# A Flamingo block with Wc and down products on fp32 operands, ScalarE table sets loaded by hand, and new instruction orders

### What does this kernel compute?

```python
x = x + tanh(g_xattn[0]) * L0_xattn(layernorm(x), ctx)   # 4 key groups; ends in out @ Wc.T + bc, Wc [256, 256]
x = x + tanh(g_ffn[0]) * L0_ffn(layernorm(x))            # below
x = x + tanh(g_xattn[1]) * L1_xattn(layernorm(x), ctx)   # 8 key groups, no product behind it
x = x + tanh(g_ffn[1]) * L1_ffn(layernorm(x))            # 8 experts, 2 of them weighed in by token, and a shared one

def L0_ffn(x):                       # x [tokens, 256]
    h = silu(x @ w_gate) * (x @ w_up)        # [tokens, 1024]
    h = keep_the_2_largest_of_every_4(h)     # by absolute value
    return h @ w_down                        # [1024, 256]
# L1_ffn: per expert silu(x @ w1.T) * (x @ w3.T), weighed, @ w2.T; weights from sqrt(softplus(x @ gate_w.T)), top 2
```

### What does the change do?

Four things: Wc and the down weights stay fp32 tiles (`wc_f`, `down_f`), loaded into place, and their left operands are plain fp32 copies of the PSUM banks (`at_f`, `ht_f`), so that no hi and lo parts are made for these products; each is one fp32 matmul per 128 rows instead of three fp32r ones. The table sets of ScalarE are loaded by `preload_act_table_set` ahead of the waits. The load of w13 waits for the landed w_down instead of its split. The merge orders of all four engines are new.

```diff
 ORDER = {
-    "PE": ("001001000110000011101011011001010100110011111010001001110110010000000100101110001110001101011101"
+    "PE": ("000000001000101101110101110110100101001111101000111000000100000100000101101010101110111011111101"
...
-    "Pool": ("vc01vuvkuuukkkv0ukvu1vlklk01kk1001"),
+    "Pool": ("v0vvku1vcukkuu0kkkl10lkvkvk10101"),
-    "DVE": ("00010111001k0100001011111w0000000001101011110100101000001001011010111111101110000010011111000011"
+    "DVE": ("0000110001k00001011111111000000001010111011010r0010000010010111111111101001000000001011011001111"
...
-    "Act": ("00i1kwg1u01u0u00000u01110111u10u1000101101100110010101100000100100111101111101010101110010100011"
+    "Act": ("0gk01i0uu00100100u0u1101111100100101110010100010010100101000010111111101100010000100111110110110"
...
-        down_hi = sb("down_hi", [P, I0 // P, D], F32R)
-        down_lo = sb("down_lo", [P, I0 // P, D], F32R)
-        wc_hi = sb("wc_hi", [P, KT, D], F32R)
-        wc_lo = sb("wc_lo", [P, KT, D], F32R)
+        down_f = sb("down_f", [P, I0 // P, D])
+        wc_f = sb("wc_f", [P, KT, D])
...
+        ht_f = [pt[b][:, 4:6, :].rearrange("p g (k t) -> p (g k) t", t=P) for b in range(B)]
+        at_f = [pt[b][:, 6, 0:D].rearrange("p (k t) -> p k t", k=KT) for b in range(B)]
...
# GpSimd
-                pool.wait_ge(S["c_down_lo"], 2)
+                pool.wait_ge(S["ld_down1"], 16)
                 pool.dma_start(w13_r[:, :, 0:2 * I1], ...)
...
-                    pool.tensor_tensor(down_lo[:, r, :], down_raw[part], down_hi[:, r, :].bitcast(F32), ALU.subtract)
# ScalarE
+            loaded = [None]
+            def table(wanted):
+                if is_other_set(loaded, wanted):
+                    act.preload_act_table_set(wanted)
+                    loaded.append(wanted)
+            table("exp_and_others")            # at the start, and again ahead of Tanh if another one is loaded
...
-                act.activation(wc_hi[:, :, :], wc_raw, ACT.Copy)
-                    act.activation(down_hi[:, r, :], down_raw[part], ACT.Copy)
...
+                    table(("exp_and_others", "natural_log_exp_and_others")[L])
                     act.wait_ge(q["score"], scores_before(L) + g + 1)
                     act.activation(pt[b][:, g, :], ..., ACT.Exp, ...)
...
-                act.activation(at_hi[b][:, :, :], bk[2]..., ACT.Copy)
+                act.activation(at_f[b], bk[2]..., ACT.Copy)
...
+                    table("silu_and_others")
                     act.wait_ge(q["gate"], c + 1)
                     act.wait_ge(q["rstd"], 2)
                     act.activation(sg[b][:, cols], ..., ACT.Silu, scale=rs[b][:, :])
...
-                    hi_of_hidden(b, c, bk[1 + c], CHT)
+                    act.wait_ge(q["h_ps"], c + 1)
+                    act.activation(ht_f[b][:, slots(c, CHT), :], bk[1 + c]..., ACT.Copy)
...
# and table("natural_log_exp_and_others") ahead of the router's Exp and Ln, table("silu_and_others") ahead of the experts' Silu
# TensorE
+            def whole_products(o, a, w, first, last):
+                for k in range(len(a)):
+                    done = pe.matmul(o, a[k], w[k], start=first and k == 0, stop=last and k == len(a) - 1)
+                return done
...
-                hi_products(bk[3][:, 0:D], tiles_of(at_hi[b]), tiles_of(wc_hi), tiles_of(wc_lo), True)
-                yield
-                pe.wait_ge(q["at_lo"], 1)
-                lo_products(bk[3][:, 0:D], tiles_of(at_lo[b]), tiles_of(wc_hi), True)
+                whole_products(bk[3][:, 0:D], tiles_of(at_f[b]), tiles_of(wc_f), True, True)
...
-                    pe.wait_ge(S["c_down_hi"], c + 1)
-                    pe.wait_ge(S["c_down_lo"], c + 1)
+                    pe.wait_ge(S[f"ld_down{c}"], 16)
                     r = range(CHT * c, CHT * (c + 1))
                     pe.wait_ge(q["h_hi"], c + 1)
-                    hi_products(bk[3][:, 0:D], tiles_of(ht_hi[b], r), tiles_of(down_hi, r), tiles_of(down_lo, r), c == 0)
-                    yield
-                    pe.wait_ge(q["h_lo"], c + 1)
-                    last = lo_products(bk[3][:, 0:D], tiles_of(ht_lo[b], r), tiles_of(down_hi, r), c == 1)
+                    last = whole_products(bk[3][:, 0:D], tiles_of(ht_f[b], r), tiles_of(down_f, r), c == 0, c == 1)
# VectorE
-                dve.tensor_tensor(wc_lo[:, :, :], wc_raw, wc_hi[:, :, :].bitcast(F32), ALU.subtract)
...
-                lo_of_x(b, 0, bk[2])
...
-                lo_of_hidden(b, 0, bk[1], CHT)
...
-                lo_of_hidden(b, 1, bk[2], CHT)
```

More of the change, by code:

```diff
@@ L26, with is_other_set @@
     "PE": (
-        "001001000110000011101011011001010100110011111010001001110110010000000100101110001110001101011101"
-        "111110110010111001110000101011001011000100101100111101001011"
+        "000000001000101101110101110110100101001111101000111000000100000100000101101010101110111011111101"
+        "100110000101101010011100111100110000010101011111100111"
     ),
     "Pool": (
-        "vc01vuvkuuukkkv0ukvu1vlklk01kk1001"
+        "v0vvku1vcukkuu0kkkl10lkvkvk10101"
     ),
     "DVE": (
-        "00010111001k0100001011111w0000000001101011110100101000001001011010111111101110000010011111000011"
-        "0000111111110000000r11101111011abaabbab1100011a0ba0ba1a0a1b0bb011000101101010101101"
+        "0000110001k00001011111111000000001010111011010r0010000010010111111111101001000000001011011001111"
+        "1111110000000001a1010111100a1a1aa0a0abbabab1101b10b1bb01b0001100111101101101"
     ),
     "Act": (
-        "00i1kwg1u01u0u00000u01110111u10u1000101101100110010101100000100100111101111101010101110010100011"
-        "00101001010101101101"
-    ),
-}
+        "0gk01i0uu00100100u0u1101111100100101110010100010010100101000010111111101100010000100111110110110"
+        "00011001111011011"
+    ),
+}
+def is_other_set(loaded, wanted):
+    return loaded[-1] != wanted
 def flamingo_block(nc, x, keys_in, params, const, wc_t, w_up, w_down, w13, w2, out):
@@ L151, in flamingo_block @@
         up_raw = [staged[k][:, 0:2 * I0] for k in range(KT)]
-        down_raw = [staged[half][:, 2 * I0:3 * I0].rearrange("p (k n) -> p k n", n=D) for half in range(2)]
+        ht_f = [pt[b][:, 4:6, :].rearrange("p g (k t) -> p (g k) t", t=P) for b in range(B)]
+        at_f = [pt[b][:, 6, 0:D].rearrange("p (k t) -> p k t", k=KT) for b in range(B)]
         ot = [pt[b][:, 0, :] for b in range(B)]
@@ L158, in flamingo_block @@
         k_raw = hid[1][0:KEY_ROWS, 0:2 * B * T].rearrange("p (t n) -> p t n", t=2)
-        wc_raw = hid[0][:, 0:KT * D].rearrange("p (k n) -> p k n", k=KT)
         cross, sums = ([pt[b][:, g, :].bitcast(BF16).rearrange("p (c a e n) -> p c a e n", c=2, a=2, e=2) for b in range(B)]
@@ L170, in flamingo_block @@
             c_ones c_round c_split c_k0 c_k1 c_vzero c_v0 c_v1 c_half c_tie c_hidzero c_w2zero
-            c_tg c_gate_hi c_gate_lo c_wc_hi c_wc_lo c_up_hi c_up_lo c_down_hi c_down_lo""".split()
+            c_tg c_gate_hi c_gate_lo c_up_hi c_up_lo""".split()
         S = {n: ctx.enter_context(nc.semaphore(n)) for n in once_names}
@@ L238, in _ @@
             sp.dma_start(par[:, :], params).then_inc(S["ld_par"], 16)
-            sp.dma_start(wc_raw, wc_t.rearrange("(k p) n -> p k n", p=P)).then_inc(S["ld_wc"], 16)
+            sp.dma_start(wc_f[:, :, :], wc_t.rearrange("(k p) n -> p k n", p=P)).then_inc(S["ld_wc"], 16)
             for part in range(2):
@@ L245, in _ @@
                 rows = w_down[CH * half:CH * (half + 1), :]
-                sp.dma_start(down_raw[half], rows.rearrange("(k p) n -> p k n", p=P)).then_inc(S[f"ld_down{half}"], 16)
+                sp.dma_start(down_f[:, CHT * half:CHT * (half + 1), :], rows.rearrange("(k p) n -> p k n", p=P)).then_inc(S[f"ld_down{half}"], 16)
             for b in range(B):
@@ L380, in gates @@
             def gates():
+                table("exp_and_others")
                 act.wait_ge(S["ld_par"], 16)
@@ L383, in gates @@
                 act.activation(gate_hi, gate_raw, ACT.Copy).then_inc(S["c_gate_hi"], 1)
-                yield
-            def round_wc():
-                act.wait_ge(S["ld_wc"], 16)
-                act.activation(wc_hi[:, :, :], wc_raw, ACT.Copy).then_inc(S["c_wc_hi"], 1)
                 yield
@@ L398, in round_weights @@
                         yield
[L399 to L403, removed]
             def hi_of_x(b, n):
@@ L456, in stream @@
                 act.wait_ge(q["on_t"], 1)
-                act.activation(at_hi[b][:, :, :], bk[2][:, 0:D].rearrange("p (k t) -> p k t", k=KT), ACT.Copy)\
+                act.activation(at_f[b], bk[2][:, 0:D].rearrange("p (k t) -> p k t", k=KT), ACT.Copy)\
                    .then_inc(q["at_hi"], 1)
@@ L472, in stream @@
                     yield
-                    hi_of_hidden(b, c, bk[1 + c], CHT)
+                    act.wait_ge(q["h_ps"], c + 1)
+                    act.activation(ht_f[b][:, slots(c, CHT), :], bk[1 + c][:, :].rearrange("p (k t) -> p k t", t=P),
```

(28 more changed lines are left out.)

### What does the profiler show before the change?

How to read it: one execution, slowest core, us unless ns; L and a number is a source line. 1 busy time by engine, 2 the same in 40 slices (tenths; PEclk the granted TensorE clock), 3 DMA queues, 4 the chain that set the end, 5 groups by cost and what they waited for, 6 DMA issues and landing times.

```text
span 118.7 us, 1966 instructions; the slowest of 8 cores (116.7 to 118.7 us)
## 1 busy us (share of the span) xinstructions
PE 88.8 (75%) x474; PEld 67.1 (57%) x474; DVE 75.0 (63%) x196; ACT 60.7 (51%) x119; POOL 36.2 (30%) x50
## 2 busy tenths in 40 slices
PE   0005592997779979489766999998655999997990
PEld 0004592625358658289753666433243999985990
DVE  1376769495541898997887966240575168768462
ACT  0058391946967434432241496398522497378520
POOL 5050749269379437800107000000003064000000
PEclk9999999999999999977999555799995589999999
DMA  1999990000000000899930000000000000000002
GB/s 38 196 254 179 357 344 31 0 0 0 3 6 0 0 3 0 337 444 388 406 72 0 0 0 0 0 0 6 0 0 0 0 3 3 0 6 0 0 0 88
DMA packets 4778, 9.39 MB, mean 79 GB/s; under 512 B 272, under 2 KB 3904, under 8 KB 4512
## 3 DMA queue, kind: packets, MB, share of 16 engines
q0 software_dynamic: 1888, 4.87, 13.7%
q1 hardware_dynamic: 2624, 4.14, 12.8%
q10 hardware_dynamic: 256, 0.27, 0.7%
HBM read 6.58 MB, written 0.26 MB: 58 GB/s over the span
## 4 chain that ended last, share of the span: by engine, by line
PE 55%; DVE 13%; issue 12%; ACT 8%; DMA 7%; SPq 1%; DVEq 1%; POOL 0%; ACTq 0%; POOLq 0%
PE bank L532 10%; PE bank L538 9%; PE bank L546 8%; PE bank L600 7%; DMA staged<-in_w_up 7%; PE bank L622 6%; PE bank L611 6%; PE bank L566 3%; ACT pt L441 2%; PE bank L587 2%; PE bank L534 2%; DVE mx L866 2%; DVE stat L825 1%; DVE hid L917 1%; DVE xr L899 1%
## 5 line engine op out<-in xcount | busy, mean ns | idle before, releaser
L866 DVE TENSOR_REDUCE mx<-bank 128x4 fp32r<-128x512 f32 x24 | 15.5, 684 | 8.5 <-PE bank L600 8.5
L342 POOL TENSOR_TENSOR rs<-ve,neg_half 128x1 f32<-128x1 f32 x8 | 4.5, 571 | 45.7 <-DVE ve L836 45.7
L600 PE MATMUL bank<-k,qt 96*128 96x256 f32 (+1 forms) x32 | 12.4, 495 | 4.0 <-ACT qt L420 2.9
L441 ACT ACTIVATE pt<-bank 128x512 f32<-128x512 f32 x24 | 12.6, 607 | 3.0 <-PE bank L611 3.0
L566 PE MATMUL bank<-ident_r,ht_lo 128*96 128x128 f32 x32 | 5.3, 335 | 9.9 <-ACT ident_r L377 9.3
L326 POOL TENSOR_TENSOR up_lo<-staged,up_hi 128x1024 fp32r<-128x1024 f32 x4 | 9.6, 2406 | 9.3 <-ACT up_hi L397 9.3
L600 PEld LDWEIGHTS bank<-k,qt 96*128 96x128 f32 x32 | 7.9, 291 | 6.0 <-issue 5.5
L611 PE MATMUL bank<-qt,k 100*128 100x512 f32 (+1 forms) x24 | 10.7, 521 | 0.4 <-ACT pt L441 0.4
L566 PEld LDWEIGHTS bank<-ident_r,ht_lo 128*96 128x96 f32 x32 | 4.9, 248 | 10.5 <-issue 10.5
L449 ACT ACTIVATE ht_hi<-bank 128x384 fp32r<-128x384 f32 (+2 forms) x14 | 6.7, 491 | 8.2 <-PE bank L546 8.2
L546 PE MATMUL bank<-cst,hid 128*128 128x128 f32 x42 | 7.2, 290 | 3.4 <-DVE hid L961 2.7
(11 more groups left out here) (129 smaller groups left out, 207.1 us busy)
## 6 DMA issues: line engine op xcount, KB each, us to landing
w_r<-in_w POOLq DMA_DIRECT2D x1, 3168.0 KB, 11.5
staged<-in_w_up SPq DMA_DIRECT2D x4, 512.0 KB, 10.7
w_r<-in_w POOLq DMA_DIRECT2D x1, 1536.0 KB, 12.4
staged<-in_w_down SPq DMA_DIRECT2D x2, 512.0 KB, 12.1
x<-in_x SPq DMA_DIRECT2D x2, 128.0 KB, 3.5
hid<-in_wc_t SPq DMA_DIRECT2D x1, 256.0 KB, 5.7
out<-x SPq DMA_DIRECT2D x2, 128.0 KB, 1.7
par<-in_params SPq DMA_DIRECT2D x1, 206.0 KB, 5.4
```

What stands on the lines that cost most here:

```text
L441: act.activation(pt[b][:, g, :], score_bank(b, SLOT_OF[L][SCORES, g])[:, :], ACT.Exp, scale=float(HD[L]) ** -0.5).then_inc(q["exp"], 1)
L600: last = pe.matmul(score_bank(b, slot)[:, ng * T * i:ng * T * (i + 1)], qt[b][0:MAX_ROW, t, P * j:P * (j + 1)], k[0:MAX_ROW, ng * t:ng * ( ...
L866: dve.tensor_reduce(mx[b][:, t, own * part:own * (part + 1), 0:ng], s, AX.X, ALU.max, negate=True)\
```

### What were the times without the change?

| what | before |
|---|---|
| median of 3 runs | 121.59 us (120.93 to 121.93) |
| profiled execution, its own time | 120.28 us |
| its span on the slowest core (all cores) | 118.7 us (116.7 to 118.7) |
| granted TensorE clock, by core | 0.913 to 0.928 |
| busy: PE matmul / weight load | 88.8 us (75%) / 67.1 us (57%) |
| busy: DVE / ACT / POOL | 75.0 / 60.7 / 36.2 us |
| chain that ended last: PE / DVE / issue / ACT / DMA | 55 / 13 / 12 / 8 / 7% |

### Did it help?

Faster: a run takes 5.1% less time than it did.

The changed kernel takes 114.67 us (median of 4 runs, 114.32 to 116.6) against 121.48 us of the kernel before on the same chips: ratio 0.949, 95% interval 0.944 to 0.954. It is 6.8 us faster by the medians; the forecast was 119.1 us. In some executions the cores of one die run longer and the time is some per cent higher; medians and ranges are of all executions, ratios of the undisturbed ones.

The account below looks back on a forecast made before the run. Up to 61 us no single engine was taken to bound the kernel, behind 90 us TensorE; -1.28 - 1.0 - 0.8 - 0.3 - 0.8 + 1.7 = -2.5 us gave 119.1 us, 8 times in 10 within 116.0 to 122.3.

Parts of the forecast that it names:

- The sum: Whole kernel: gains of 1.28, 1.0, 0.8, 0.3 and 0.8 us against 1.7 us added, net -2.5 us.
- Behind 90 us TensorE bounds it: Kernel behind 90 us: TensorE is the bound and the change touches little but step order; no gain was listed.
- The clock as a risk only: FFN 0: longer products at halved clock add 3.4 instead of 1.7 us; with bad orders 123 us; slower by over 1%: 0.13.
- 1.28 us ahead of Silu: Table load on the chain at 36.50 us: loaded before the gate product's wait, nearly all 1.28 us goes.
- 1.0 us at the start: Table load at 7.11 us: loading earlier starts the query path sooner, limited by w_up landing; worth 1.0 us.
- fp32 tiles at 0.43 us, 1.7 us on the path: 20 fp32 tiles of 256 columns: 0.43 us each instead of 3 x 0.12, adding 1.7 us, nearly all on the path.
- Lo parts and splits, 0.8 + 0.3 + 0.8 us: Gains: down products' lo parts 0.8 us, Wc 0.3 us, less VectorE and GpSimd work giving earlier hand-overs 0.8 us.

### Why the gain was 6.8 us and not 2.5 us

The prediction was right in direction and too small: it said 119.1 us, between 116.0 and 122.3, and 114.67 us came. The main cause is the new orders, on a program from which the lo parts and weight splits are gone. With the orders of before and all else changed the kernel took 120.09 us, 0.995 of the kernel before (0.991 to 0.999), so 4.6 of the 5.1 points hang on the orders. With the lo parts and splits put back into the new orders it took 124.46 and, placed better, 121.83 us, so the orders without the shorter program were not shown to give anything.

The orders act in two ways. Stream 0's router and first experts fill gaps that stream 1 leaves in attention 1, and TensorE's clock is at half for less of the time. Filler matmuls (useless ones in TensorE's gaps, which raise the clock) tell the two apart in part. From ratios to the kernel before:

| step | ratios | points |
|---|---|---|
| removed work and table loads, with filler, old orders | 0.973 to 0.959 | 1.4 (1.7 us) |
| new orders, with filler in both | 0.959 to 0.941 | 1.8 (2.2 us) |
| clock: filler gives the kernel before 2.7 points, the changed one 0.9 | (1 - 0.973) - (0.949 - 0.941) | 1.8 or so (2.2 us) |

The intervals of the second and third row are about one point wide to each side, so this table leaves the ranking open. It also gives the clock too much and the order of work too little: 10 filler matmuls in the changed kernel left its slowest core at 0.955, where one stretch at half clock still cost 3.45 us (112.6 us of span, against 109.0 to 109.5 us on the cores of the same execution at full clock). So the changed kernel loses more to the clock than 0.9 points. The profiled executions say more; stream 1's stages on the slowest core, in us:

| kernel | FFN 0 added at | from there to attention 1 added | from there to the last add |
|---|---|---|---|
| before | 60.7 | 27.6 | 27.9 |
| old orders, all else changed | 59.8 | 27.9 | 28.1 |
| the same with filler (full clock) | 60.0 | 25.0 | 26.8 |
| changed | 59.2 | 26.9 | 23.9 |
| changed with filler, slowest core (half clock in attention 1) | 59.1 | 26.9 | 24.1 |
| changed with filler, a core at full clock | 59.1 | 23.4 | 24.0 |

In the last stage, between the old orders and the new, 2.9 us are the order of work at full clock (26.8 to 23.9) and 1.3 us the clock (28.1 to 26.8). In attention 1 the slowest core of the changed kernel has a stretch at half clock as before and gains 0.7 us. By these rows the filling of gaps is the larger part of what the orders give there. They are of single executions, so the share stays rough. Clear beyond the intervals is that filler alone made the kernel before 2.7% faster, and the one with the old orders and all else changed 3.6% faster.

Step by step:

- **The sum had no term for the orders.** This is the step that failed. It added up operations removed and added, and took the orders only as what lets gains through or takes them back. The orders are worth 4.6 points, some 5.6 us. What the trace shows in their place: stream 0 ends attention 1 at 77.1 us, 9.0 us ahead of stream 1, where before it was 3.1 us (85.2 and 88.3 us). Its router and first experts run at 81 to 88 us in gaps that TensorE had there.
- **"Behind 90 us TensorE bounds it, and there the change touches little but the order of steps."** The prediction took the order there for no gain; just there lie 4.0 of the 6.2 us by which the last add came earlier: from stream 1's end of attention 1 to the last add it took 27.9 us before and 23.9 us after. In the kernel before TensorE was busy 6.20 of the 9 us up to 89 us, and then got a clock of 0.52 (near 1.2 GHz) for the next 7 us; in the changed kernel the clock stayed at 1.00 (2.4 GHz) throughout that stage. The clock is the smaller part of the 4.0 us: with filler and the old orders the stage took 26.8 us at 1.00. When the experts of both streams were held back until attention 1 had ended in both, the kernel took 123.52 us, 8.9 us more, and this stage 34.6 us, at a clock of 0.5 for much of it.
- **The clock as a risk only.** The prediction named the halved clock as a way to become slower through longer products. It missed the other sign: a clock lost behind thin stretches is time that can be had back by filling them. The page before showed it: 9 of its 40 slices have a clock digit below 9.
- **The table loads, 1.28 us ahead of Silu and 1.0 us at the start.** Together 2.3 us were expected; with the automatic loads put back the changed kernel took 116.91 us, 0.964 against 0.949, so 1.9 us (the intervals leave about 0.6 to 3 us). The size was about right. But that holds with the new orders. With the old ones the load at the start moved from 7.11 to 1.98 us and the first query copy came no earlier (12.32 us before, 12.82 us then), behind the copy of w_up in ScalarE's queue. The new order puts it ahead of w_up: 10.63 us with automatic loads, 9.93 us with the load by hand, and attention 0 of stream 0 ends at 27.6 us instead of 31.3 us. There is a price that the prediction had not: six loads instead of four, and one of 1.28 us stands on the chain at 83.91 us. The Trainium skill ("ScalarE: Activation LUTs", What ACT_TABLE_LOAD costs) gives about 1.28 us for the load and about 1.38 us for a drain. The load agrees; of the drain the rows here show nothing: in the kernel before the load is at 36.50 us and Silu starts at 37.80 us, 0.02 us behind its end. By this measurement 1.28 us is the whole price.
- **fp32 tiles at 0.43 us, 1.7 us on the path.** Measured 0.43 us a tile (1.73 us for four). The number came out, though the row it was estimated from, 1.07 us for values products of 512 columns, gives 0.53 us when halved. How much was on the path was not isolated; with the lo parts, the splits and the tables it came to the 0.5% gained with the old orders (1.4 points near full clock). The removed items and this one nearly cancel there. So the predicted net of -2.5 us for the operations was itself too large for the orders they were reasoned in (0.6 us), and most of the gain that came was another one.
- **Lo parts and splits, 0.8 + 0.3 + 0.8 us.** Not separated. Put back into the new orders they cost 7 and 10 us by two placings (121.83 and 124.46 us against 114.67 us), which shows how closely an order and its work are fitted, and not what the work is worth.

### What carries over to other kernels?

Read the granted clock as time: at half clock the experts' matmul pairs started every 0.58 us instead of every 0.32 us, and one such stretch cost a core 3.45 us. Useless matmuls in the gaps ahead of it (17 of 0.23 us here, for 2.7 to 3.6%) measure that price and win it back; look at the slowest core, as 10 of them in the changed kernel did not reach it. With two streams, try to let one lead by enough that its next dense stage fills the other's thin one; price a change of order by what fills the gaps, not by the operations alone. Shorter or earlier operations give little while the in-order queues still have them wait behind something else, so change the work and the order together.

### What did the runs show of the hardware?

- The clock can fall without a long pause. In the kernel before TensorE was idle 2.8 of the 9 us from 80 to 89 us, in gaps of at most 0.94 us, and the granted clock was at half behind them; with filler in the gaps it stayed at 0.985 or more on all cores. The Trainium skill ("TensorE: Matmul & The Clock Gate", What's actually happening) says that the throttled state is the default and that activity releases it. The filler runs agree on the activity. On the default, the granted clock reads 1.00 from the start, but the changed kernel's first 8 matmuls (turns of 128x96 with the identity) took 1.51 us at 8.96 us, like 8 of them at half clock (1.52 us at 64.33 us) and unlike 8 at full clock (0.87 us at 54.03 us): the pace agrees with the page, the column does not show it.
- The clock differs between cores that run the same program at the same time: after the change, 0.951 to 0.985. The metric is the slowest core, and in the profiled execution that was one at 0.955. Cores also differ without it: with filler and the old orders, all at 0.997 or more, the spans are 111.1 to 114.4 us.
- GpSimd can hold VectorE up. The same VectorE operation (gate times bias plus x, 128x256 fp32, all operands in SBUF) took 0.48 to 0.49 us, but 2.54 us when it started just behind a GpSimd subtraction of 2.4 us. Timeline of the kernel before:

```profile
11.75 0.48 DVE L889 SCALAR_TENSOR_TENSOR xr<-par,tg,x 128x256 f32<-128x256 f32 x1
...
16.71 4.87 POOL L326 TENSOR_TENSOR up_lo<-staged,up_hi 128x1024 fp32r<-128x1024 f32 x2 [1.60 <-ACT up_hi L397]
16.82 2.54 DVE L889 SCALAR_TENSOR_TENSOR xr<-par,tg,x 128x256 f32<-128x256 f32 x1
```

In the changed kernel the second of them ran at 17.28 us, ahead of the next such subtraction (17.88 us), in 0.49 us. With the splits of the down weights back in the new orders a comparison of 0.42 us took 2.43 us at 36.59 us, just behind the start of a GpSimd subtraction at 36.35 us. The Trainium skill ("SBUF — State Buffer", SBUF: two separate sides) says that the two engines share a port pair that is locked for a whole instruction, also between a VectorE operation with two SBUF inputs and a GpSimd one that reads SBUF; the rows agree. The new orders avoid one such wait, and the removed splits made another where they were put back.
